# Causal convolution of a Mamba layer: diagonal matrices kept in HBM, and two of its four taps moved from TensorE to VectorE

### Which function is being tuned?

```python
# one sequence per core: x is [2048, 1024], inner width 2048
xz = layernorm(x) @ W_in                      # 1024 -> 4096
xc, z = split(xz)
xt[c, t] = sum(conv_w[c, j] * xc[c, t - 3 + j] for j in range(4))   # per channel, zeros before t = 0
u  = silu(xt)
dt_raw, B_raw = split(u @ W_x)                # 16 + 16
dt = clip(softplus(dt_raw @ W_dt + b_dt), 1e-4, 1.0)
ub = u * (B_raw @ W_Bp)
h[t] = h[t - 1] * (1 - dt[t]) + ub[t]
x  = x + ((h + D_param * u) * silu(z)) @ W_out
x  = x + ffn(layernorm(x)); x = x + attention(layernorm(x)); x = x + ffn(layernorm(x))
```

### Which lines change?

The diagonals hold the two youngest taps only (j = 2, 3; high and low part, two halves: 8 matrices of a pair instead of 16). GpSimd builds them in block 0 alone and stores each set of 256 KB to HBM; for pairs 8 to 31 the SyncE queue loads them back into the two buffers. For the two oldest taps VectorE computes `old = w0 * xcr(shift 1) + w1 * xcr(shift 2)` in four instructions, which read and compute in f32 and write bf16 at the end; TensorE adds `old` to the convolution's sum with one product by the identity for each half. In the loop `old_taps(n + 7)` stands between the two `ub` products of pair n.

```diff
         def conv(n):
             k, p = divmod(n, 8)
             e.wait_ge(m_diag, n + 1)
+            if n >= 8:
+                e.wait_ge(d_dg[n % 2], 16 * ((n - 8) // 2 + 1))
             e.wait_ge(m_xcev, n + 1)
...
             for half in range(2):
                 for hl in range(2):
-                    for j in range(4):
-                        col = ((half * 2 + hl) * 4 + j) * P
-                        i = e.matmul(psb[2 + half], diag[n % 2][:, col:col + P],
-                                     xcr[n % 2][:, half * 520 + 1 + j:half * 520 + 1 + j + TCM],
-                                     start=(hl == 0 and j == 0), stop=(hl == 1 and j == 3))
+                    for j in range(2):
+                        col = ((half * 2 + hl) * 2 + j) * P
+                        e.matmul(psb[2 + half], diag[n % 2][:, col:col + P],
+                                 xcr[n % 2][:, half * 520 + 3 + j:half * 520 + 3 + j + TCM],
+                                 start=(hl == 0 and j == 0), stop=False)
+            e.wait_ge(m_old, n + 1)
+            for half in range(2):
+                i = e.matmul(psb[2 + half], ident[:], old[n % 2][:, half * TCM:(half + 1) * TCM],
+                             start=False, stop=True)
             i.then_inc(m_cv, 1)
...
+        def old_taps(n):          # VectorE
+            p = n % 8
+            e.wait_ge(m_xcev, n + 1)
+            e.wait_ge(m_diag, n + 1)
+            if n >= 2:
+                e.wait_ge(m_cv, n - 1)
+            for half in range(2):
+                ci = 2 * p + half
+                e.drain()
+                e.tensor_scalar(tmp[:], xcr[n % 2][:, half * 520 + 1:half * 520 + 1 + TCM],
+                                convw[:, 4 * ci:4 * ci + 1], None, op0=ALU.mult)
+                e.drain()
+                i = e.scalar_tensor_tensor(old[n % 2][:, half * TCM:(half + 1) * TCM],
+                                           xcr[n % 2][:, half * 520 + 2:half * 520 + 2 + TCM],
+                                           convw[:, 4 * ci + 1:4 * ci + 2], tmp[:],
+                                           op0=ALU.mult, op1=ALU.add)
+            i.then_inc(m_old, 1)
...
-        for g in range(5):
+        w_cast(0)
+        w_cast(1)
+        for g in range(2, 5):
             w_cast(g)
+            old_taps(g - 2)
...
         m_evac(1, 3)
+        old_taps(7)
         xp_out(0)
         for k in range(NKM):
             for p in range(8):
                 n = 8 * k + p
                 ub_out(n, 0)
+                if k + 1 < NKM and p >= 1:
+                    old_taps(n + 7)
                 ub_out(n, 1)
                 clip(n)
...
+            if k + 1 < NKM:
+                old_taps(8 * k + 15)
             m_evac(k + 2, 0)
...
         def taps(n):              # GpSimd
...
-            e.tensor_copy(blocks(xcr[n % 2][:], 1, 520, 2, 3), blocks(halo[:], 8 * p + 1, 4, 2, 3))
+                e.wait_ge(m_old, n - 1)
+            i = e.tensor_copy(blocks(xcr[n % 2][:], 1, 520, 2, 3),
+                              blocks(halo[:], 8 * p + 1, 4, 2, 3))
+            if n >= 8:
+                i.then_inc(m_diag, 1)
+                return
+            if n >= 2:
+                e.wait_ge(d_dgst[n % 2], 16 * (n // 2))
...
-            e.tensor_mul(blocks(diag[n % 2][:], 0, P, 16, P), one, each).then_inc(m_diag, 1)
+            e.tensor_mul(blocks(diag[n % 2][:], 0, P, 8, P), one, each).then_inc(m_diag, 1)
+            e.wait_ge(m_diag, n + 1)
+            e.dma_start(dg_c[p * P:(p + 1) * P, :], diag[n % 2][:]).then_inc(d_dgst[n % 2], 16)
...
+        def load_diag(n):         # SyncE
+            if n < NPAIR:
+                if n == 8:
+                    e.wait_ge(d_dgst[0], 16 * 4)
+                    e.wait_ge(d_dgst[1], 16 * 4)
+                e.wait_ge(m_cv, n - 1)
+                p = n % 8
+                e.dma_start(diag[n % 2][:], dg_c[p * P:(p + 1) * P, :]).then_inc(d_dg[n % 2], 16)
```

More of the change, by code:

```diff
@@ L69, in build_nc @@
     xs3 = nc.dram_tensor("xs3", [L, D], F32)
+    dg_c = nc.dram_tensor("dg_c", [8 * P, 1024], BF16)
     wgu_c = nc.dram_tensor("wgu_c", [H, 2048], BF16)
@@ L84, in build_nc @@
     halo = sb("halo", BASE + 1216, 64, BF16)
-    whl = sb("whl", BASE + 1344, 128, BF16)
+    whl = sb("whl", BASE + 1344, 64, BF16)
     bns = sb("bns", BASE + 1632, 24, F32)
@@ L112, in build_nc @@
     ub = [sb(f"ub{i}", F0 + 155648 + i * 4096, 1024, F32) for i in range(2)]
-    diag = [sb(f"diag{i}", F0 + 163840 + i * 4096, 2048, BF16) for i in range(2)]
+    diag = [sb(f"diag{i}", F0 + 163840 + i * 2048, 1024, BF16) for i in range(2)]
+    old = [sb(f"old{i}", F0 + 167936 + i * 2048, 1024, BF16) for i in range(2)]
     xcr = [sb(f"xcr{i}", F0 + 172032 + i * 2080, 1040, BF16) for i in range(2)]
@@ L122, in build_nc @@
     xt = [sb(f"xt{i}", F0 + 191040 + i * 4096, 1024, F32) for i in range(4)]
+    tmp = sb("tmp", F0 + 207424, 512, F32)
     win_stage = [sb(f"win_stage{i}", F0 + o, 2048, F32)
@@ L160, in build_nc @@
                                            S("d_wout"))
+    d_dgst, d_dg = [S("d_dgst0"), S("d_dgst1")], [S("d_dg0"), S("d_dg1")]
     d_win = [S(f"d_win{i}") for i in range(4)]
@@ L183, in build_nc @@
                                             S("m_xnt"))
+    m_old = S("m_old")
     m_xpe, m_ub, m_clip, m_scan, m_y, m_res = (S("m_xpe"), S("m_ub"), S("m_clip"), S("m_scan"),
@@ L300, in sp_program @@
         e.dma_start(mask[:], mask_e[:]).then_inc(d_mask, 16)
+        def load_diag(n):
[6 more added lines that the diff above has]
+                e.dma_start(diag[n % 2][:], dg_c[p * P:(p + 1) * P, :]).then_inc(d_dg[n % 2], 16)
         for k in range(NKM):
+            load_diag(8 * k + 8)
+            load_diag(8 * k + 9)
             for tt in range(4):
@@ L310, in sp_program @@
                 e.dma_start(xt[tt][:], src[t * P:(t + 1) * P, :]).then_inc(d_x[tt], 16)
-            for tt in range(4):
+            for p in range(2, 6):
+                load_diag(8 * k + 8 + p)
+            for tt in range(2):
+                e.wait_ge(m_xn, 4 * (k + 2) + tt + 1)
+                t = 4 * k + tt
+                e.dma_start(xt[tt][:], x_ext[t * P:(t + 1) * P, :]).then_inc(d_x[tt], 16)
+            load_diag(8 * k + 14)
+            load_diag(8 * k + 15)
+            for tt in range(2, 4):
                 e.wait_ge(m_xn, 4 * (k + 2) + tt + 1)
@@ L1207, in dve_program @@
         for hl in range(2):
-            dst = blocks(whl[:], 4 * hl, 8, NCI, 4)
+            dst = blocks(whl[:], 2 * hl, 4, NCI, 2)
             if hl == 0:
-                e.tensor_copy(dst, blocks(convw[:], 0, 4, NCI, 4))
+                e.tensor_copy(dst, blocks(convw[:], 2, 4, NCI, 2))
                 e.drain()
             else:
-                e.tensor_sub(dst, blocks(convw[:], 0, 4, NCI, 4), blocks(whl[:], 0, 8, NCI, 4)
+                e.tensor_sub(dst, blocks(convw[:], 2, 4, NCI, 2), blocks(whl[:], 0, 4, NCI, 2)
                              ).then_inc(m_init, 1)
-        for g in range(5):
+        w_cast(0)
+        w_cast(1)
+        for g in range(2, 5):
             w_cast(g)
+            old_taps(g - 2)
         m_stats(1, 0)
@@ L1220, in dve_program @@
         w_cast(5)
+        old_taps(3)
         m_rstd(1, 0, 4)
@@ L1224, in dve_program @@
         w_cast(6)
+        old_taps(4)
         w_cast(7)
+        old_taps(5)
+        old_taps(6)
         m_evac(1, 0)
@@ L1278, in taps @@
                 e.wait_ge(m_cv, n - 1)
-            e.tensor_copy(blocks(xcr[n % 2][:], 1, 520, 2, 3), blocks(halo[:], 8 * p + 1, 4, 2, 3))
-            row = list(ident[:].ap[0])
-            one = bass.AP(ident[:].tensor, ident[:].offset, [row, [0, 16], [1, P]])
-            w = whl[:, 16 * p:16 * (p + 1)]
-            each = bass.AP(w.tensor, w.offset, [list(w.ap[0]), [1, 16], [0, P]])
-            e.tensor_mul(blocks(diag[n % 2][:], 0, P, 16, P), one, each).then_inc(m_diag, 1)
+                e.wait_ge(m_old, n - 1)
+            i = e.tensor_copy(blocks(xcr[n % 2][:], 1, 520, 2, 3),
[5 more added lines that the diff above has]
+                e.wait_ge(d_dgst[n % 2], 16 * (n // 2))
+            row = list(ident[:].ap[0])
+            one = bass.AP(ident[:].tensor, ident[:].offset, [row, [0, 8], [1, P]])
+            w = whl[:, 8 * p:8 * (p + 1)]
+            each = bass.AP(w.tensor, w.offset, [list(w.ap[0]), [1, 8], [0, P]])
+            e.tensor_mul(blocks(diag[n % 2][:], 0, P, 8, P), one, each).then_inc(m_diag, 1)
+            e.wait_ge(m_diag, n + 1)
+            e.dma_start(dg_c[p * P:(p + 1) * P, :], diag[n % 2][:]).then_inc(d_dgst[n % 2], 16)
         def gated(n):
```

### What did one profiled run look like?

The page is one execution under the profiler, slowest core; times in us unless marked ns, Lnnn a source line. Parts: engine busy times, 40 slices in busy tenths (PEclk is TensorE's granted clock), DMA queues, the critical chain, the costliest instruction groups (busy, mean ns, idle before and its releaser), DMA issues.

```text
span 1918.0 us, 22943 instructions; the slowest of 8 cores (1906.9 to 1918.0 us)
## 1 busy us (share of the span) xinstructions
PE 1782.2 (93%) x8600; PEld 810.6 (42%) x8600; DVE 697.7 (36%) x1047; ACT 473.1 (25%) x591; POOL 248.1 (13%) x235
## 2 busy tenths in 40 slices
PE   5989989988988999999999789989969999999999
PEld 2433433433434444444444344444424444444444
DVE  5366366366374213223112165174323132231111
ACT  2266166165262102102011001241212021020110
POOL 3646155165011000000000100000000000000000
PEclk9999999999999999999999889999989999999999
DMA  8886564433604811021110833042570110210101
GB/s 273 164 121 110 122 99 67 115 48 59 198 22 143 263 66 44 23 88 45 44 44 1 165 114 135 21 182 89 176 241 23 66 45 23 88 45 36 53 1 55
DMA packets 48523, 178.12 MB, mean 93 GB/s; under 512 B 6399, under 2 KB 6655, under 8 KB 46112
## 3 DMA queue, kind: packets, MB, share of 16 engines
q1 hardware_dynamic: 34560, 116.48, 18.8%
q0 software_dynamic: 5792, 31.79, 11.7%
q10 hardware_dynamic: 8064, 28.38, 3.9%
HBM read 174.87 MB, written 52.43 MB: 119 GB/s over the span
## 4 chain that ended last, share of the span: by engine, by line
PE 80%; DVE 7%; DMA 4%; issue 3%; ACT 3%; DVEq 2%; SPq 0%; ACTq 0%
PE ps_s L517 33%; PE ps_s L618 15%; PE ps_s L402 8%; PE ps_s L492 5%; PE ps_s L441 4%; PE ps_s L728 3%; PE ps_s L657 3%; PE ps_s L645 3%; PE ps_s L686 3%; DMA ar<-xs 2%; DVE bns L910 2%; DVE th L965 1%; DVE ub L977 1%; DMA wd<-wd_c 1%; DVEq L980 1%
## 5 line engine op out<-in xcount | busy, mean ns | idle before, releaser
L517 PE MATMUL ps_s<-xnt,wgu 128*128 128x512 bf16 x3072 | 675.0, 382 | 17.6 <-DVE hsb L1000 15.5
L517 PEld LDWEIGHTS ps_s<-xnt,wgu 128*128 128x128 bf16 x3072 | 301.1, 98 | 384.1 <-issue 30.7
L618 PE MATMUL ps_s<-wd,hsb 128*128 128x512 bf16 x1536 | 335.7, 381 | 0.0
L789 ACT ACTIVATE gs<-ps_s 128x512 f32<-128x512 f32 x192 | 114.8, 598 | 768.4 <-PE ps_s L517 768.2
L1000 DVE TENSOR_TENSOR hsb<-gs,ps_s 128x512 bf16<-128x512 f32 x192 | 132.0, 687 | 463.4 <-ACT gs L789 462.9
L402 PE MATMUL ps_s<-xnt,win 128*128 128x512 bf16 x1024 | 240.9, 390 | 2.7 <-DVE win L944 1.4
L618 PEld LDWEIGHTS ps_s<-wd,hsb 128*128 128x128 bf16 x1536 | 150.7, 98 | 183.1 <-issue 3.9
L402 PEld LDWEIGHTS ps_s<-xnt,win 128*128 128x128 bf16 x1024 | 97.5, 100 | 130.4 <-issue 28.5
L1069 DVE SCALAR_TENSOR_TENSOR xr<-ps_s,xr 128x512 f32<-128x512 f32 x64 | 41.2, 686 | 253.0 <-PE ps_s L618 253.0
L441 PE MATMUL ps_s<-xcr,diag 128*128 128x512 bf16 x512 | 120.5, 389 | 10.0 <-ACT u L760 10.0
L1284 POOL TENSOR_TENSOR diag<-ident_s,whl 128x2048 bf16<-128x2048 bf16 x32 | 116.1, 3627 | 0.0
(11 more groups left out here) (99 smaller groups left out, 1155.1 us busy)
## 6 DMA issues: line engine op xcount, KB each, us to landing
xr<-xs SPq DMA_DIRECT2D x52, 512.0 KB, 3.9
wgu<-wgu_c SPq DMA_DIRECT2D x48, 512.0 KB, 10.8
xt<-x SPq DMA_DIRECT2D x26, 512.0 KB, 9.1
wgu_c<-wgu_i POOLq DMA_DIRECT2D x24, 512.0 KB, 10.1
wd<-wd_c SPq DMA_DIRECT2D x48, 256.0 KB, 7.4
ar<-xs SPq DMA_DIRECT2D x20, 512.0 KB, 5.5
win_stage<-w_in SPq DMA_DIRECT2D x8, 1024.0 KB, 15.8
xs<-xt SPq DMA_DIRECT2D x16, 512.0 KB, 3.7
```

The source lines that it names most:

```text
L517: i = e.matmul(psb[2 * (hi % 2) + gu], wgu[hi][:, col:col + P], fxnt[c % 2][:, dj * 512:(dj + 1) * 512], start=(dj == 0), stop=(dj == ND - 1))
L618: i = e.matmul(psb[4 + 2 * (tt % 2) + half], hsb[hi][:, tt * P:(tt + 1) * P], wd[hi][:, half * 512:(half + 1) * 512], start=(hi == 0), sto ...
L789: e.activation(gs[hi % 2][:], psb[2 * (hi % 2)], AF.Silu, scale=1.0 / 127.0).then_inc(f_silu, 1)
```

### How fast was the old version?

| | |
|---|---|
| runs (3) | 1922.77, 1923.58, 1976.57 us; median 1923.58 |
| profiled execution | 1919.54 us; span of its slowest core 1918.0 us (cores 1906.9 to 1918.0) |
| mean granted TensorE clock of the cores | 0.976 to 0.979 |
| PE busy | 1782.2 us, 93% |
| DVE busy | 697.7 us, 36% |
| ACT busy | 473.1 us, 25% |
| POOL busy | 248.1 us, 13% |
| convolution matmuls, L441 | 512, 120.5 us busy, mean 389 ns |
| diagonal builds on POOL, L1284 | 32, 116.1 us busy, mean 3627 ns |
| gate product on POOL, L1296 | 32, 67.9 us busy, mean 2121 ns |
| chain that ended last | PE 80%, DVE 7%, DMA 4%, issue 3%, ACT 3% |

### What was predicted before the run?

VectorE's loop was to replace TensorE as the limit, with a stall on GpSimd. Loop pairs +27 us, first pairs -6 us, prologue -10 us with some 3 us returning: net +14 us, 1,934 us, range 1,903 to 1,956.

### Did it help?

Run time went up by 2.0%.

The changed kernel takes 1962.4 us (median; 1958.9 to 2009.9) against 1923.2 us: 1.0204 times the time before, 95% interval 1.0189 to 1.0218. One run of a set is sometimes far above the others for both kernels; the ratios leave those out. The profiled execution has a span of 1959.8 us on its slowest core (before: 1918.0 us), and a mean granted clock of 0.958 there (before: 0.977).

The account below looks back on a forecast made before the run.

Parts of the forecast that it names:

- TensorE's saving: 32 convolutions: six of sixteen matmuls go, 1.3 us each, 42 us in all, leaving TensorE about 10 us a pair.
- The clip: VectorE's clip, 3.3 us beside GpSimd's 3.6 us diagonal build, waits for GpSimd; freed, it takes near 0.8 us.
- The new stall: Old taps run beside GpSimd's gate (2.1 us); if the tensor_scalar waits for GpSimd, a pair grows by 1.5 us.
- The pair and the block: Loop blocks: a pair takes 13.2 us with the stall; 21 pairs 1.3 us longer, three first pairs 2 us shorter.
- The prologue: Eight prologue pairs save 10 us, of which some 3 us return as the last waits for its old taps.
- The step that failed: block 0: First loop block, counted like the other two in +27 us and -6 us, with no term for data loads.
- The forecast's slow case: TensorE's longer pauses lower its clock, projections run at half speed in many pairs: about 1,970 us; slower by over 2%, chance 0.13.
- The sum: Whole kernel: +27 us, -6 us, prologue -10 us with some 3 us returning; net +14 us, 1,934 us.

### Why was the prediction right about the loop and wrong about the time?

The kernel became 39 us slower (1962.4 against 1923.2 us), where 14 were forecast. The main cause has two parts. About 17 us are VectorE's wait for x in block 0 (14.8 to 20.4 us on the eight cores): with nothing changed but the queue's order, x ahead of the diagonals, the kernel took 1945.0 instead of 1962.4 us. Most of the other 22 us are the old taps, which hold up VectorE's loop more than the change saves elsewhere. With x first and the diagonals from HBM, blocks 1 and 2 took 146.3 and 145.3 us with two taps on VectorE, and 130.2 each with all four on TensorE. Most of that difference is a wait for GpSimd's gate: with the gate shortened in these two blocks alone they took 133.4 and 133.5 us, and the kernel 1923.8, 21 less than 1945.0.

- **TensorE's saving.** The prediction took 1.3 us off each convolution, 42 us in all, and held that VectorE would replace TensorE as the limit. Right: in the prologue a convolution takes TensorE 2.16 us where it took 3.46, and in the loop TensorE idles 84 us for VectorE's `ub` at the small product that waits for it (40.5 us before); one wait of 26 us in that sum is the wait for x in block 0.
- **The clip.** It was said to wait for GpSimd's diagonal build and to be freed. Right: it takes 0.69 us in the loop, where its mean was 1.66 and it took 3.3 beside the build. The prediction did not draw from it that this part of the change is a gain by itself: with the diagonals from HBM and all four taps left on TensorE, blocks 1 and 2 took 130.2 us each, against 139.0 and 137.6 before (the kernel as a whole took 1929.0 us, since its prologue and block 0 got longer).
- **The new stall.** The tensor_scalar was said to wait for the gate, 1.5 us a pair. Right: 1.92 us beside the gate and 0.50 alone, 1.43 us a pair when the gate was shortened. The Trainium skill, page "SBUF — State Buffer", section "SBUF: two separate sides", calls the port pair that VectorE shares with GpSimd an exclusive lock, which the loser waits for rather than sharing; the 1.92 and 0.50 us agree.
- **The pair and the block.** 13.2 us a pair and 7 us more a block were forecast; 12.77 us a pair, and 7.1 and 7.0 us in blocks 1 and 2, were measured. That the block fits so well is partly luck, as block 1 of the slowest core shows. From its first scan to its last, seven pairs took 4.6 us longer, not 9. The first pair, which has no old taps and was said to get 2 us shorter, took 11.68 us as before. And the block's end took 3.4 us longer, for which the sum had no term.
- **The prologue.** A gain of 7 us was forecast: 10 from eight shorter convolutions, less 3 for a wait on the last old taps. None came (the prologue ends at 95.4 us, at 95.3 before, as means over the cores). This term was mis-sized: TensorE waits for old taps at three places, 6.3 to 9.1 us in all on the eight cores, and on the slowest core the projection behind the first wait takes 5.30 us instead of 3.62.
- **The step that failed: block 0.** The sum counted it like blocks 1 and 2, 7 us longer, and no term stood for data; the diagonals' traffic was taken as free. It took 25.0 us longer: 18 us beyond the forecast, and with the prologue's missing 7 that is the gap between 14 and 39 us. The page before showed DMA busy shares of 0.8 in the first 140 us, and the diff showed a wait on the convolution of pair 7 placed ahead of x in one queue; the two together are the cause. Either alone does less: with x first it landed in 10 to 20 us instead of 27 to 61, and with the order kept but 8 MB of weights issued later it landed in 7 to 14. In that last run the wait came back on the diagonals (14 to 25 us) and nothing was gained. The Trainium skill, page "DMA: Bandwidth & Descriptors", section "Issuing engines are not separate DMA queues", says that DMAs started by SyncE, ScalarE and GpSimd run on the same 16 engines; that loads issued by GpSimd slow x on SyncE's queue agrees.
- **The clock.** The forecast's slow case, about 1,970 us, had TensorE's clock fall in its longer pauses. The time came near it, but by another way. The granted clock did fall in blocks 1 and 2 (0.91 to 0.94 on the eight cores, 0.96 to 0.98 before), yet with x first it was no higher (0.89 to 0.94) and the kernel 17 us faster.
- **The sum.** 14 us on the profiled execution's 1919.5 give the 1,934 us of the forecast; on the median of 1923.6 they give 1,938. The prediction does not say from which it counts.

What stays open: how much of block 0's loss would remain if neither x nor the diagonals waited. Every kernel with reloaded diagonals showed some wait for data there on at least part of its cores, and moving the weights' loads only moved the wait.

With the same work of the old taps moved into VectorE's wait for the logarithm the kernel came to 1922.3 us, the time before and no better. Its blocks 1 and 2 took 134.2 and 133.7 us, more than the 130.2 of the kernel that left all four taps on TensorE. In these blocks the 1.3 us taken from each convolution bought nothing that freeing the clip had not given already. Two things stand against it there: the old taps at a block's end still ran beside the gate, and TensorE's granted clock was 0.92 to 0.95, against 1.00 on seven cores of the four-tap kernel. How much each of them costs was not measured alone.

### What carries over to other kernels?

When work moves from the busiest engine to another, add up the other engine's whole loop for one round, waits included, and look for the pause that the new work can fill: the same four instructions cost 23 us more between the two products than behind the clip. When a change has parts that can be built alone, time each alone: here, in blocks 1 and 2, one part gained 7 to 9 us a block and the other lost 15 to 16. Before adding a round trip to HBM, look at the DMA share of the stretch in which it must land, and at what stands behind it in its queue: here a load that waited for compute held up the loads behind it by up to 20 us, and these then stood behind 8 MB of other loads and took up to 61 us to land.

### What did the runs show of the hardware?

The wait of VectorE for GpSimd is not one of tensor_scalar alone. At a block's end, the instruction of the old taps with two input tensors in SBUF, 0.75 us elsewhere, takes 2.45 us beside the gate (timeline of the changed kernel, GpSimd and VectorE):

```profile
366.39 2.35 POOL L1368 TENSOR_TENSOR yb<-th,sz 128x1024 bf16<-128x1024 f32 x1 [1.42 <-DVE th L1035]
...
366.84 2.45 DVE L992 SCALAR_TENSOR_TENSOR old<-xcr,convw,tmp 128x512 bf16<-128x512 bf16 x1
```

The product `ub`, which reads one operand from PSUM, does not wait: in the kernel before, one that starts 0.97 us into a gate product of 2.13 us takes 0.69 us, as much as without a gate.

TensorE's granted clock fell with the longer pauses. The projection of 16 matmuls behind a wait of 5.91 us in the changed kernel took 5.95 us instead of 3.63; the granted clock was 0.59 from 303 to 309 us, between its upper level (1.00, 2.4 GHz) and its lower (0.50, 1.2 GHz). Within the pairs that cost little, since VectorE sets their length: after this projection its scan waited 3.20 us instead of 2.74. At the end of block 1, where VectorE waits for TensorE, it cost 2.2 us on the slowest core: from the transposes behind the last sum to the next small projection are 9.25 us, where it was 7.03. With four taps on TensorE and the diagonals from HBM the clock held on seven of the eight cores (1.00 in blocks 1 and 2): on core 0 the projections behind waits of 2.17 and 1.85 us took 3.63 us. On the slowest core of that run they took 4.99 and 5.31 us behind waits of the same length.
